# The first four tiles of a mixture-of-experts layer normalised and turned in the attention ahead of it

## The edit

In the attention, GpSimd computes the inverse roots by a power of -0.5: those of tiles 0 to 3 in step 4, those of tiles 4 to 13 after the last step. VectorE normalises tiles 0 to 3 in the last step, TensorE turns them ahead of the tail's first warming matmuls, and ScalarE copies them to `xnT`. In the experts, the first group's turn and its copy are gone, and so are ScalarE's roots with their function load, VectorE's inversions, and the 8 + 2 warming matmuls at the start (`BEFORE_TURN`, `BEHIND_TURN`). The roots of the last two tiles are made on GpSimd there.

```diff
+FIRST = 4
+def inverse_roots(chip, chain, pool, tiles):
+    n = tiles.stop - tiles.start
+    chain(pool.tensor_scalar(chip.wide[:, tiles], chip.moments[:, tiles, 1], LN_EPS, 1.0, ALU.add, ALU.mult))
+    return pool.tensor_tensor(chip.roots[:, tiles], chip.wide[:, tiles], chip.minus_half[:, :].to_broadcast([P, n]), ALU.pow)
+
+def normalised(eng, chip, t):
+    return eng.tensor_scalar(chip.xn[:, t, :], chip.x[:, t, :], chip.moments[:, t, 0:1], chip.roots[:, t:t + 1],
+                             ALU.subtract, ALU.mult)
...
 # attention_all, TensorE
             weigh(B - 1, (B - 1) % 2, H // QUARTER - 1)
+            pe.wait_ge(first_normed, 1)
+            for t in range(FIRST):
+                i = pe.transpose(c.psum[MAXB[0]][:, t * P:(t + 1) * P], c.xn[:, t, :], c.ident[:, :])
+            i.then_inc(first_turned, 1)
             keep_warm(c, pe, SCB[0], TAIL_WARM)
 # attention_all, ScalarE
             take_pv(B - 1, 1)
+            act.wait_ge(first_turned, 1)
+            act.activation(c.xnT[:, 0:FIRST * P], c.psum[MAXB[0]][:, :], ACT.Copy)
             take_o(B - 1)
 # attention_all, VectorE
+                    if ends and h == LAG:
+                        dve.wait_ge(first_rooted, 1)
+                        for t in range(FIRST):
+                            i = normalised(dve, c, t)
+                        i.then_inc(first_normed, 1)
 # attention_all, GpSimd
+                if b == 4:
+                    pool.wait_ge(measured, FIRST)
+                    inverse_roots(c, chain, pool, slice(0, FIRST)).then_inc(first_rooted, 1)
+            pool.wait_ge(measured, TILES - OWN)
+            inverse_roots(c, chain, pool, slice(FIRST, TILES - OWN))
...
 # experts
-    BEFORE_TURN = {"capacity": 8, "nearest": 16, "top": 8}[kind]
-    BEHIND_TURN = {"capacity": 2, "nearest": 4, "top": 2}[kind]
+    BEFORE_TURN = {"capacity": 0, "nearest": 16, "top": 8}[kind]
+    BEHIND_TURN = {"capacity": 0, "nearest": 4, "top": 2}[kind]
 # experts, TensorE
             def turn(g):
-                at_least(pe, norm.copied, g - 1)
+                if shared and g == 0:
+                    return
+                at_least(pe, norm.copied, g - 1 - shared)
...
             def logits_of(g):
-                pe.wait_ge(norm.copied, g + 1)
+                at_least(pe, norm.copied, g + 1 - shared)
...
             pe.wait_ge(weights_in, n_weights_in)
-            pe.wait_ge(norm.copied, 1)
+            at_least(pe, norm.copied, 1 - shared)
 # experts, ScalarE
-            act.activation(warm[:, 0:1], c.eps[LN_EPS], ACT.Sqrt)
-            if shared:
-                for tiles, ready in ((EARLY, 0), (LATE, 1)):
-                    at_least(act, norm.spread, ready)
-                    act.activation(norm.rstd[:, tiles], norm.st[:, tiles, 1], ACT.Sqrt, bias=c.eps[LN_EPS]).then_inc(norm.rooted, 1)
-            else:
+            if not shared:
+                act.activation(warm[:, 0:1], c.eps[LN_EPS], ACT.Sqrt)
...
             act.activation(warm[:, 1:2], c.eps[LN_EPS], ACTF)
-            norm.scalar(act, 0, TURNED[0])
+            if not shared:
+                norm.scalar(act, 0, TURNED[0])
 # experts, VectorE
-                for n, (tiles, groups) in enumerate(((EARLY, (0, 1)), (LATE, (norm.groups - 1,)))):
-                    dve.wait_ge(norm.rooted, n + 1)
-                    dve.reciprocal(norm.rstd[:, tiles], norm.rstd[:, tiles]).then_inc(norm.inverted, 1)
-                    dve.wait_ge(norm.inverted, n + 1)
...
+                for g in (1, norm.groups - 1):
+                    if g > 1:
+                        dve.wait_ge(norm.rooted, 1)
+                    for t in norm.of(g):
+                        i = normalised(dve, c, t)
+                    i.then_inc(norm.normed, 1)
 # experts, GpSimd
-                pool.wait_ge(norm.inverted, 1)
+                making = Chain(pool, made)
                 for g in BESIDE:
                     for t in norm.of(g):
-                        i = pool.tensor_scalar(c.xn[:, t, :], c.x[:, t, :], norm.st[:, t, 0:1], norm.rstd[:, t:t + 1],
-                                               ALU.subtract, ALU.mult)
+                        i = normalised(pool, c, t)
+                        if t == norm.per * g:
+                            pool.wait_ge(norm.spread, 1)
+                            inverse_roots(c, making, pool, LATE).then_inc(norm.rooted, 1)
                     i.then_inc(normed_beside, 1)
-                making = Chain(pool, made)
```

More of the change, by code:

```diff
@@ L107, in __init__ @@
         self.moments = sb("moments", [P, TILES, 2])
+        self.roots, self.wide, self.minus_half = sb("roots", [P, TILES]), sb("wide", [P, TILES]), sb("minus_half", [P, 1])
         self.xnT = sb("xnT", [P, N])
@@ L217, in tensor, with scalar @@
         i.then_inc(self.turned, 1)
-    def scalar(self, act, g, bank, place=0, n=1):
-        act.wait_ge(self.turned, g + n)
+    def scalar(self, act, g, bank, place=0, n=1, skipped=0):
+        act.wait_ge(self.turned, g + n - skipped)
         width = self.per * P
@@ L283, in attention_all @@
         measured = sem("measured")
+        first_rooted, first_normed, first_turned = sem("first_rooted"), sem("first_normed"), sem("first_turned")
         dve_own, pool_own = sem("dve_own"), sem("pool_own")
@@ L884, in _ @@
                     pool.iota(c.rev[:, :], [[-1, 32]], base=32, channel_multiplier=0, allow_small_or_imprecise_dtypes=True)
+                    chain(pool.memset(c.minus_half[:, :], -0.5))
+                if b == 4:
[3 more added lines that the diff above has]
+            inverse_roots(c, chain, pool, slice(FIRST, TILES - OWN))
 class Keys:
@@ L1240, in turn @@
                 elif shared:
-                    norm.tensor(pe, xr, g, TURNED[g], norm.normed, count=min(g, 2) + 1)
+                    norm.tensor(pe, xr, g, TURNED[g], norm.normed, count=min(g, 2))
                 else:
@@ L1276, in count_places @@
                 pe.wait_ge(sel_ready, 1)
-                pe.wait_ge(made, 3)
+                pe.wait_ge(made, 4)
                 bank = c.psum[COUNTS]
@@ L1336, in _ @@
                 if host is not None and n == KEYS_AT:
-                    pe.wait_ge(norm.copied, norm.groups)
+                    pe.wait_ge(norm.copied, norm.groups - shared)
                     host.tensor_keys(pe)
@@ L1423, in _ @@
                     if n and n == TURN_AT[g]:
-                        norm.scalar(act, g, TURNED[g])
+                        norm.scalar(act, g, TURNED[g], skipped=int(shared))
                 if K > 1 and n == UNITS_BEFORE_EXP:
@@ L1468, in _ @@
                 i.then_inc(norm.spread, 1)
-                for n, (tiles, groups) in enumerate(((EARLY, (0, 1)), (LATE, (norm.groups - 1,)))):
-                    dve.wait_ge(norm.rooted, n + 1)
-                    dve.reciprocal(norm.rstd[:, tiles], norm.rstd[:, tiles]).then_inc(norm.inverted, 1)
-                    dve.wait_ge(norm.inverted, n + 1)
-                    for g in groups:
-                        for t in norm.of(g):
-                            i = dve.tensor_scalar(c.xn[:, t, :], c.x[:, t, :], norm.st[:, t, 0:1], norm.rstd[:, t:t + 1],
-                                                  ALU.subtract, ALU.mult)
-                        i.then_inc(norm.normed, 1)
+                for g in (1, norm.groups - 1):
[4 more added lines that the diff above has]
+                    i.then_inc(norm.normed, 1)
             else:
```

## The computation

```python
x = x + _L0_xattn_ref(_layernorm(x), ctx, Wq, Wk, Wv, Wo, bo)      # 8 batches x 256 tokens, 128 wide, 16 heads
x = x + _L0_ffn_ref(_layernorm(x), wg, w1, w2, w3, sw1, sw2, sw3)

def _layernorm(x, eps=1e-05):
    m = jnp.mean(x, axis=-1, keepdims=True)
    v = jnp.var(x, axis=-1, keepdims=True)
    return (x - m) / jnp.sqrt(v + eps)

def _L0_ffn_ref(...):                      # 32 experts, 4 per token, capacity 320, and one shared expert
    scores = softmax(xf @ wg.T)            # over all tokens: places in an expert are counted over all batches
    ...
    h = silu(xe @ w1) * (xe @ w3)
    out = h @ w2 * gate
    return y + silu(xf @ sw1) * (xf @ sw3) @ sw2
```

## Baseline

| | us |
|---|---|
| median of 3 runs (lowest to highest) | 419.23 (419.02 to 422.24) |
| profiled execution, its time | 420.08 |
| profiled execution, span of the slowest core (core 0) | 418.4 |
| spans of the eight cores | 410.7 to 418.4 |
| busy in the span: TensorE matmuls, weight loads | 370.1, 270.9 |
| busy in the span: VectorE, ScalarE, GpSimd | 249.9, 260.6, 149.1 |

### Profiler output for the unedited kernel

How to read it: one execution, slowest core, us unless ns; L and a number is a source line. 1 busy time by engine, 2 the same in 40 slices (tenths; PEclk the granted TensorE clock), 3 DMA queues, 4 the chain that set the end, 5 groups by cost and what they waited for, 6 DMA issues and landing times. The chain is left out here.

```text
span 418.4 us, 9285 instructions; the slowest of 8 cores (410.7 to 418.4 us)
## 1 busy us (share of the span) xinstructions
PE 370.1 (88%) x3301; PEld 270.9 (65%) x3301; DVE 249.9 (60%) x789; ACT 260.6 (62%) x604; POOL 149.1 (36%) x318
## 2 busy tenths in 40 slices
PE   4598999999998987899997998989878978999996
PEld 1365656665664643478895655988555545999995
DVE  5976777777777732349575673777556755342121
ACT  5167888887886884676864457324452355775753
POOL 7455383483352110539975541250122101000000
PEclk9599999999999999999999999999999999999999
DMA  6614556556446400550201598120400000000000
GB/s 175 129 42 115 148 159 153 136 161 165 123 141 179 174 2 1 164 229 2 75 2 31 107 289 345 40 75 16 188 2 0 2 1 3 0 2 7 4 0 9
DMA packets 39782, 37.61 MB, mean 90 GB/s; under 512 B 3717, under 2 KB 36664, under 8 KB 38712
## 3 DMA queue, kind: packets, MB, share of 16 engines
q1 hardware_dynamic: 39736, 37.01, 30.5%
HBM read 29.78 MB, written 7.21 MB: 88 GB/s over the span
## 5 line engine op out<-in xcount | busy, mean ns | idle before, releaser
L701 DVE TENSOR_REDUCE a_nmax<-bank 128x2 f32<-128x512 f32 x128 | 82.5, 687 | 28.7 <-PE bank L417 27.9
L636 ACT ACTIVATE a_probs<-bank 128x512 f32<-128x512 f32 x128 | 70.2, 607 | 13.7 <-PE bank L440 13.0
L417 PE MATMUL bank<-ks,qs 96*128 96x256 bf16 x256 | 49.5, 274 | 4.6 <-DMA ks<-a_k_dram 3.8
L2273 PE MATMUL bank<-xnT,expert_weights 128*128 128x128 f32 x384 | 50.9, 277 | 0.0
L440 PE MATMUL bank<-qs,ks 128*128 128x256 bf16 x256 | 48.8, 274 | 2.2 <-ACT qs L604 2.2
L2273 PEld LDWEIGHTS bank<-xnT,expert_weights 128*128 128x128 f32 x384 | 46.5, 192 | 0.7 <-issue 0.4
L1863 DVE TENSOR_REDUCE h_nmax<-bank 128x2 f32<-128x512 f32 (+1 forms) x48 | 30.0, 643 | 16.6 <-PE bank L1848 13.0
L458 PE MATMUL bank<-a_probs,vaug 128*32 128x256 f32 x512 | 34.3, 385 | 2.5 <-ACT a_probs L636 2.5
L1944 ACT ACTIVATE own_probs<-bank 128x512 f32<-128x512 f32 (+1 forms) x48 | 26.2, 561 | 14.6 <-PE bank L1933 14.3
L440 PEld LDWEIGHTS bank<-qs,ks 128*128 128x128 bf16 x256 | 20.9, 97 | 18.0 <-issue 7.3
L1296 PE MATMUL bank<-xnT,expert_weights 128*128 128x256 f32 x132 | 31.0, 384 | 0.6 <-ACT xnT L223 0.3
(11 more groups left out here) (338 smaller groups left out, 763.2 us busy)
## 6 DMA issues: line engine op xcount, KB each, us to landing
expert_weights<-in_f_weights SPq DMA_DIRECT2D x8, 1024.0 KB, 11.6
expert_weights<-in_f_weights SPq DMA_DIRECT2D x8, 792.0 KB, 6.5
ks<-a_k_dram SPq DMA_DIRECT2D x32, 96.0 KB, 4.1
expert_weights<-in_f_weights SPq DMA_DIRECT2D x4, 768.0 KB, 10.2
qs<-a_q_dram SPq DMA_DIRECT2D x14, 192.0 KB, 4.0
a_k_dram<-a_parts SPq DMA_DIRECT2D x8, 192.0 KB, 2.0
a_q_dram<-a_parts SPq DMA_DIRECT2D x7, 192.0 KB, 2.1
ks<-a_k_dram SPq DMA_DIRECT2D x6, 192.0 KB, 3.2
```

The lines of the kernel that those rows point to most:

```text
L417: i = pe.matmul(bank[:, t * S:(t + 1) * S], q[:, t * P:(t + 1) * P], k, start=True, stop=True)
L636: act.activation(probs[:, h % (2 * QUARTER), :], c.psum[SCB[(H * b + h) % len(SCB)]][:, :], ACT.Exp, scale=SCALE).then_inc(exp_done, 1)
L701: dve.tensor_reduce(nmax[:, h // 8, :, h % 8], c.psum[MAXB[h % 2]][:, :].rearrange("p (t k) -> p t k", t=2), AXX, ALU.max, negate=True).th ...
L2273: i = pe.matmul(bank[:, b * P:(b + 1) * P], self.w[:, e, b, :], h.xnT, start=True, stop=True)
```

## Expected

TensorE bounds the stretch where the change acts; -1.8 us at the first router product plus 0.3 us in the attention's tail gives -1.5, or about -1.1 by the load's other count: 417.9 us, range 416.2 to 420.4.

## Timing with the edit

New time over old: 0.9925, so faster.

| | us |
|---|---|
| before, median of 20 runs (lowest) | 420.4 (418.0) |
| with the change, median of 20 runs (lowest) | 418.01 (413.99) |
| ratio of the change to before, 95% interval | 0.9925, 0.9902 to 0.9947 |
| profiled execution with the change: time, span of the slowest core (core 5) | 416.48, 414.4 |
| profiled spans of the eight cores, before and with the change | 410.7 to 418.4, 411.4 to 414.4 |

The change makes the kernel faster by 0.75%, which is 3.1 us of 419.23 (2.2 to 4.1 us): more than twice the 1.3 us that was forecast. The ratio leaves out the executions in a slower state, into which a program on all eight cores falls now and then whatever the kernel, so it is not the ratio of the two medians, which hold all runs and differ by 2.4 us.

What follows compares the result with a forecast made beforehand.

Steps and rivals of the forecast that it cites:

- sum of -1.5: Whole change: -1.8 us at the first router product plus 0.3 us in the attention's tail, giving -1.5 us.
- its other one of -1.1: Whole change: about -1.1 us instead of -1.5 if the second small load's landing counts from the issue's end.
- the load as the new limit: Experts' start: first router product waits for the second small load, there at about 170.15; starts 1.8 us earlier, not 4.6.
- The tail's cost: Attention's tail: four transposes, about 0.6 us, ahead of the warming; the wait hides 0.3, the other 0.3 us lengthens the chain.
- The other roots and VectorE's four tiles: GpSimd's other roots and VectorE's four tiles were claimed to fall into idle time; no size given.
- the order behind the router products: TensorE in the experts: behind the router products the order is unchanged and shifts as a whole.
- Unit 0 did come 4.6 us earlier: Experts' start: the first expert unit can run right behind the barrier, about 4.6 us earlier than 169.64.
- the two function loads: Experts' start: the change takes them, with the root, first normalisation and first turn, out of the start.
- GpSimd's four tiles do not bind: Experts' start: GpSimd's four tiles, 3.44 us plus a short root, end near 169.5 and do not bind.
- The strongest way to the other side: Around the barrier, without warming matmuls: 1.2 GHz for 3 to 4 us into the router products costs about 2 us, ending at 419.8.

## Looking back

### Why the prediction was right in its direction and too small in its size

The forecast was 417.9 us, 1.3 us faster than the 419.23 it started from (its sum of -1.5 gives 417.7, and its other one of -1.1 gives 418.1), and the change measured 0.9925 of before, 3.1 us faster with an interval of 2.2 to 4.1. That the measured median, 418.01, lies beside the forecast is luck: the kernel before, run again beside it, had a median of 420.4. Positions below are in us behind the start of the experts' block, taken at ScalarE's first function load there. The chain in question is TensorE's: unit 0, the second group's turn, unit 1, the first router product, the third group's turn, and so on to the turn of all router scores. A unit is the up products of one expert, a turn the transposes of a group of four tiles; four cores of the eight are undisturbed, which means that the small loads land in time there and the clock stays up.

**The main cause.** The change shortens the chain from the barrier to the router's scores: from the block's start to the turn of the scores it is 15.9 us before and 12.3 us on the four undisturbed cores of eight, 12.9 us as the mean of all eight, so 3.0 us less on average. What is won there stays to the end: on the mean of the cores the block is 3.1 us shorter, and behind it both kernels take 192.0 us. It needs both parts of the change. With the roots early alone the scores were turned 1.4 us earlier and the kernel took 0.9966 of before; with the first four tiles early alone and eight of the old warming matmuls back, with which the clock held, 2.3 us earlier. Together they give 3.6 us, almost the sum, because each part takes its own wait out of the chain: the roots alone leave the first group's turn and copy ahead of unit 0, the tiles alone leave the second group waiting for ScalarE's function load and roots. The Trainium skill, in "ScalarE: Activation LUTs", section "What ACT_TABLE_LOAD costs", puts the load of a function table at about 1283 ns and, with a drain, a whole switch at about 2.66 us; the trace agrees on the load, with 1.28 us for each one, but a whole switch is shorter here: ScalarE's next instruction starts 1.29 us behind the load's start.

**The step that failed: the load as the new limit.** The prediction let the first router product wait for the second small load (`before`), 4.8 us from issue to landing, and so cut the gain to 1.8 us. That figure was of one core. In the same execution of the kernel before the other seven cores show 2.5 to 2.7 us, and with the change six of eight show 2.5 to 2.8. On those six the load is there before TensorE needs it, and the product starts at +3.3 us (later only where the clock fell), which is 3.7 us earlier than before. The load bound, as the prediction had it, on two cores only (3.5 and 4.0 us to landing), where the product came 0.6 and 1.1 us late. With both loads issued in the attention the product was at +3.3 on all eight cores and no earlier, so something else is the limit there: VectorE takes the last two tiles' statistics first (0.7 us) and then normalises the second group, TensorE waits 0.72 us for it, and unit 1 follows.

**The tail's cost was over-sized.** The four transposes were put at 0.6 us, of which 0.3 would lengthen the tail of the attention. From the last weighted sum to the turn of its heads it took 1.87 us before (158.52 to 160.39 on core 0) and 1.92 with the change (157.66 to 159.58 on core 5): 0.05 us. From that sum to the start of the experts it is 6.46 us before and 6.48 or 6.49 with the change, on every core: 0.02 us.

```profile
158.52 1.07 PE L458 MATMUL bank<-a_probs,vaug 128*32 128x256 f32 x16 [0.52 <-ACT a_probs L636]
```

The transposes' row is 0.66 long, but the next instruction starts 0.49 behind their start, and the turn 0.43 behind the start of the two warming matmuls, whose row is 0.59 long. Lengths of back-to-back rows on TensorE overlap; the step from start to start is what counts.

**What held, and what held only in part.** The other roots and VectorE's four tiles did fall into idle time, and the order behind the router products did shift as a whole. Unit 0 did come 4.6 us earlier, as forecast. Of the two function loads that the prediction took out of the start, one is still there (1.28 us, ScalarE's first instruction of the block), but TensorE does not wait for it. That GpSimd's four tiles do not bind would have been true with the product as late as forecast; with the earlier product they do bind, by little. On core 0 with the change, where the block starts at 162.98, they end 4.32 us behind the start, and the third group's turn, which waits for them, starts at 4.37:

```profile
164.85 0.66 PE L232 MATMUL bank<-ident,xn 128*128 128x128 f32 x4 [0.72 <-DVE xn L142]
164.91 2.39 POOL L142 TENSOR_SCALAR xn<-x,moments,roots 128x128 f32<-128x128 f32 x3
...
166.30 1.04 PE L1293 MATMUL bank<-xnT,f_router 128*32 128x512 f32 x2
...
167.35 0.42 PEld L232 LDWEIGHTS bank<-ident,xn 128*128 128x128 f32 x4 [0.92 <-POOL xn L142]
167.35 0.66 PE L232 MATMUL bank<-ident,xn 128*128 128x128 f32 x4
```

From the product's start to this turn it is 1.05 us here, 0.97 or 0.98 on the two cores with the late load, and 0.98 in the kernel before (171.97 to 172.95 on its core 0):

```profile
172.95 0.66 PE L216 MATMUL bank<-ident,xn 128*128 128x128 f32 x4
```

So GpSimd costs the undisturbed cores 0.07 us.

**The strongest way to the other side was real, but came on two cores of eight.** The prediction feared that without warming matmuls the clock falls to 1.2 GHz. With the change it did on cores 1 and 2, at a price of 1.6 us at the turn of the scores (13.88 against 12.32), near the 2 us that were named. Two other kernels showed it on all eight cores: the kernel before without its ten warming matmuls, with the scores turned 1.9 to 3.4 us later and a ratio of 1.0058, and the first four tiles early alone, without warming, which lost its gain (1.0021). So dropping the warming matmuls is by itself a loss, and not the gain. The Trainium skill, in "TensorE: Matmul & The Clock Gate", Part 1, says that the throttled state is the default and activity releases it; the traces agree, with 0.50 behind the waits and 1.00 again in the steady work that follows. In the change unit 0 stands where the warming stood, and the clock held on six cores of eight. The change with its warming matmuls kept was not run, so whether that would spare the other two their 1.6 us stays open.

Why the load lands late on some cores, and why the clock fell on cores 1 and 2 while four others with the same order of work kept theirs, stays open.

### What to carry to other kernels

Before a wait is taken for the new limit of a chain, read its length on all cores: one core's figure, and the slowest core's above all, may be the exception. When two changes both shorten a chain, look for the wait that each takes away: here they were different ones, and 1.4 us and 2.3 us came to 3.6 us together, while the second alone, without warming, came to nothing in the kernel's time. Before warming matmuls in a wait are dropped, look at the granted clock of every core: here it fell on all eight where the wait stayed, and still on two of eight where useful work took their place.

### What the runs showed of the hardware beyond that

A load of the same few kilobytes, issued at the same place, landed after 2.5 to 2.8 us on most cores and after 3.5, 4.0 or 4.8 us on single ones, not the same ones in both executions. The Trainium skill, in "DMA: Bandwidth & Descriptors", section "Latency and other measured facts", has the memory's access time rise from 0.2 us on average to 2 us at high load. By these figures (an estimate) a rise of up to 1.8 us would be large enough for the 3.5 and 4.0 us, and not quite for the 4.8; no run here shows the load on the memory as the cause.

A power on GpSimd costs by the column. The three calls with the change, as instructions of the tile `roots` on core 5 (minimum, median, maximum in ns), are of 2, 4 and 10 columns:

```profile
L137 POOL TENSOR_TENSOR roots<-wide,minus_half x3: 726/1046/1976, 112.2 to 165.3; 128x4 f32<-128x4 f32 x1, 128x10 f32<-128x10 f32 x1, 128x2 f32<-128x2 f32 x1
```

That is about 0.16 us for each column more. In the attention's idle time the 1.98 us cost nothing; in the experts the 0.73 us for two columns stands between GpSimd's first and second tile, and so ahead of the third group's turn, which on the undisturbed cores waits for GpSimd.
